# Fetching a feed-forward phase's vectors early, projecting one step later, and rotating three banks

### Which function is being tuned?

```python
q, k, v = split_heads(x @ wq + bq), split_heads(x @ wk + bk), split_heads(x @ wv + bv)
scores = jnp.einsum('bhqd,bhkd->bhqk', q, k) * scaling + attn_bias[:, None, :, :]
ctx = jnp.einsum('bhij,bhjd->bhid', softmax(scores), v)
ctx = ctx.transpose(0, 2, 1, 3).reshape(b, n, d)
x1 = rmsnorm(x + ctx @ wo + bo, alpha1, gamma1)      # alpha * x * rsqrt(mean(x * x) + eps) + gamma
ff = silu(x1 @ w1 + b1) @ w2 + b2
return layernorm(x + rmsnorm(x1 + ff, alpha2, gamma2))
```

### Which lines change?

`load_ahead` moves from batch 14 of the attention to batch 0, behind the fetch of `wo`. In the first feed-forward batch the output projections of batch 1 follow the up steps 9, 10 and 11, and the fourth stands alone behind the loop (with its residual, square and scale); the other batches keep the steps 8 to 11. All projections of that phase take three `ps_x` banks in turn, so tile 3 is the only one that waits for a residual, that of tile 0.

```diff
--- before.py
+++ after.py
@@ -594,6 +594,7 @@
                         for rest in (0, 1):
                             wait_stacked(sp, kind, 1, rest, 0)
                     sp.dma_start(wo_raw, wo.rearrange("(k p) d -> p k d", p=P)).then_inc(wo_loaded, DMA)
+                    load_ahead()
                 if last_but_two:
                     load_first_context(1)
                 if last:
@@ -607,7 +608,6 @@
                 if last_but_one:
                     sp.wait_ge(xT_split, KT * B)
                     shared.load_x1_rows(sp, x, 0)
-                    load_ahead()
                 shared.store_context(sp, ctx_dram, b, 3)
                 if first:
                     for pair in range(2):
@@ -1646,6 +1646,7 @@
 
         CTX_AT = {3: 0, 4: 1, 5: 2}
         WO_AT = {8: 0, 9: 1, 10: 2, 11: 3}
+        WO_AT_FIRST = {9: 0, 10: 1, 11: 2}
 
         block = ctx.enter_context(nc.Block())
 
@@ -1795,6 +1796,7 @@
                 shared.x1T_high(act, ps_x[k], b, k)
 
             def batch(b, first=False, two_more=True, last=False):
+                wo_at = WO_AT_FIRST if first else WO_AT
                 for j in range(JT):
                     act.wait_ge(up_ready, JT * b + j + 1)
 
@@ -1812,8 +1814,10 @@
                         split_chunk(CHUNK_AT[j])
                     if first and j in CTX_AT:
                         shared.context_high(act, ctx_hi, 1, CTX_AT[j])
-                    if not last and j - 1 in WO_AT:
-                        shared.first_square(act, b + 1, WO_AT[j - 1])
+                    if not last and j - 1 in wo_at:
+                        shared.first_square(act, b + 1, wo_at[j - 1])
+                if first:
+                    shared.first_square(act, b + 1, TT - 2)
                 if not last:
                     shared.first_square(act, b + 1, TT - 1)
                 for t in range(TT):
@@ -1843,7 +1847,7 @@
                 nc.vector.tensor_tensor(lo, buf, hi.bitcast(FP32), ALU.subtract).then_inc(chunk_lo, 1)
 
             def first_residual(b, t):
-                shared.first_residual(dve, ps_x[t % 2], b, t)
+                shared.first_residual(dve, ps_x[t % KT], b, t)
 
             def second_residual(b, t):
                 dve.wait_ge(down_ready, TT * b + t + 1)
@@ -1911,12 +1916,15 @@
                         finish(b - 1, TT - 1)
                     if first and j in CTX_AT:
                         shared.context_low(dve, ctx_hi, ctx_lo, 1, CTX_AT[j])
-                    if not last and j - 1 in WO_AT:
-                        first_residual(b + 1, WO_AT[j - 1])
+                    if not last and j - 1 in wo_at:
+                        first_residual(b + 1, wo_at[j - 1])
                         if first and j in CHUNK_AT and CHUNK_AT[j] == 2:
                             split_chunk(2)
-                        if WO_AT[j - 1] > 0:
-                            shared.first_scale(dve, b + 1, WO_AT[j - 1] - 1)
+                        if wo_at[j - 1] > 0:
+                            shared.first_scale(dve, b + 1, wo_at[j - 1] - 1)
+                if first:
+                    first_residual(b + 1, TT - 2)
+                    shared.first_scale(dve, b + 1, TT - 3)
                 if not last:
                     first_residual(b + 1, TT - 1)
                     shared.first_scale(dve, b + 1, TT - 2)
@@ -1969,14 +1977,15 @@
 
             def project_out(b, t):
 
-                if t < 2:
+                if t < KT:
                     wait_past(pe, x1T_lo_done, KT * b)
                 else:
-                    pe.wait_ge(resid1_ready, TT * b + t - 1)
-                shared.project_out(ps_x[t % 2], ctx_hi, ctx_lo, t)
+                    pe.wait_ge(resid1_ready, TT * b + t + 1 - KT)
+                shared.project_out(ps_x[t % KT], ctx_hi, ctx_lo, t)
 
             def batch(b, first=False, two_more=True, last=False):
                 pe.wait_ge(x1T_lo_done, KT * (b + 1))
+                wo_at = WO_AT_FIRST if first else WO_AT
                 for j in range(JT):
 
                     wait_past(pe, hidden_ready, JT * b + j + 1 - BUFS)
@@ -1986,11 +1995,12 @@
                     three_passes(ps_h[j % BUFS][:, :],
                                  [((w1_hi[:, k, cols], w1_lo[:, k, cols]), (x1T_hi[:, k, :], x1T_lo[:, k, :]))
                                   for k in range(KT)], up_ready)
-                    if not last and j in WO_AT:
-                        if WO_AT[j] == 0:
+                    if not last and j in wo_at:
+                        if wo_at[j] == 0:
                             pe.wait_ge(ctx_split, KT * (b + 2))
-                        project_out(b + 1, WO_AT[j])
+                        project_out(b + 1, wo_at[j])
                 if first:
+                    project_out(b + 1, TT - 1)
 
                     pe.wait_ge(chunk_lo, len(CHUNKS))
                     pe.wait_ge(shared.ctx_staged, H * B)
```

### What did one profiled run look like?

The page is one execution under the profiler, slowest core; times in us unless marked ns, Lnnn a source line. Parts: engine busy times, 40 slices in busy tenths (PEclk is TensorE's granted clock), DMA queues, the critical chain, the costliest instruction groups (busy, mean ns, idle before and its releaser), DMA issues. The chain is left out here.

```text
span 1907.8 us, 39560 instructions
## 1 busy us (share of the span) xinstructions
PE 1882.7 (99%) x10336; PEld 1601.6 (84%) x10336; DVE 1334.2 (70%) x2583; ACT 1143.3 (60%) x2059; POOL 1128.9 (59%) x1735
## 2 busy tenths in 40 slices
PE   7999999999999999999999999999999999999998
PEld 6777787777777777777779999999999999999997
DVE  6777777777777777777786666665566665566754
ACT  5777777777777777777784444433444433444432
POOL 4655544655446554465687766667666667756653
PEclk9999999999999999999999999999999999999999
DMA  5545554455454554565552222211222211222101
GB/s 162 144 130 158 151 151 130 135 152 155 136 145 135 150 158 125 150 174 152 162 156 94 89 88 88 81 48 51 84 88 88 81 45 54 84 88 88 39 20 42
DMA packets 118474, 212.26 MB, mean 111 GB/s; under 512 B 19488, under 2 KB 48672, under 8 KB 116512
## 3 DMA queue, kind: packets, MB, share of 16 engines
q1 hardware_dynamic: 118432, 211.77, 36.7%
HBM read 106.83 MB, written 41.94 MB: 78 GB/s over the span
## 5 line engine op out<-in xcount | busy, mean ns | idle before, releaser
L1097 DVE TENSOR_TENSOR pT_lo<-ps_t,pT_hi 128x512 fp32r<-128x512 f32 x512 | 349.1, 687 | 96.0 <-ACT pT_hi L846 94.2
L846 ACT ACTIVATE pT_hi<-ps_t 128x512 fp32r<-128x512 f32 x512 | 303.3, 596 | 141.4 <-PE ps_t L1383 138.0
L839 ACT ACTIVATE probs<-probs,neg_max 128x512 f32<-128x512 f32 x512 | 357.5, 721 | 32.7 <-DVE neg_max L1090 31.7
L1383 PE MATMUL ps_t<-ident,probs 128*128 128x128 f32 x2048 | 311.3, 276 | 7.1 <-DVE pT_lo L1097 4.4
L1383 PEld LDWEIGHTS ps_t<-ident,probs 128*128 128x128 f32 x2048 | 241.5, 140 | 90.6 <-issue 32.4
L1090 DVE CUSTOM_DVE_ANT_0 probs<-ps_s,adj_s 128x512 f32<-128x512 f32 x424 | 278.9, 684 | 54.9 <-PE ps_s L1375 23.1
L1903 DVE TENSOR_TENSOR h_lo<-hidden,h_hi 128x512 fp32r<-128x512 f32 x192 | 171.4, 893 | 166.4 <-ACT h_hi L1810 166.3
L698 POOL CAST tails<-k_wide 16x512 fp32r<-16x512 f32 x384 | 233.9, 609 | 50.6
L2007 PE MATMUL ps_y<-w_hi,h_hi 128*128 128x384 f32 x768 | 258.3, 336 | 0.0
L2007 PE MATMUL ps_y<-w_hi,h_lo 128*128 128x384 f32 x768 | 257.2, 335 | 0.0
L2007 PE MATMUL ps_y<-w_lo,h_hi 128*128 128x384 f32 x768 | 257.1, 335 | 0.0
(11 more groups left out here) (120 smaller groups left out, 4010.5 us busy)
## 6 DMA issues: line engine op xcount, KB each, us to landing
ctx_dram<-ctx_stage SPq DMA_DIRECT2D x128, 224.0 KB
ctx_raw<-ctx_dram SPq DMA_DIRECT2D x15, 1792.0 KB, 7.3
k_wide<-weights_hi SPq DMA_DIRECT2D x188, 96.0 KB, 2.3
q_wide<-weights_lo SPq DMA_DIRECT2D x188, 96.0 KB, 2.3
adj_first<-in_adj SPq DMA_DIRECT2D x30, 512.0 KB, 6.7
adj_s<-in_adj SPq DMA_DIRECT2D x30, 512.0 KB, 6.5
rows<-in_x SPq DMA_DIRECT2D x16, 768.0 KB, 6.1
z<-in_x SPq DMA_DIRECT2D x16, 768.0 KB, 4.7
```

What stands on the lines that cost most here:

```text
L839: nc.scalar.activation(probs[:, at, :], probs[:, at, :], ACT.Exp, scale=-1.0, bias=neg_max[:, at:at + 1]).then_inc(exp_done, 1)
L846: nc.scalar.activation(pT_hi[:, h % 2, qt, :, :], ps_t[qt % 2][:, :].rearrange("p (k i) -> p k i", k=TT), ACT.Copy)\
L1097: nc.vector.tensor_tensor(pT_lo[:, h % 2, qt, :, :].rearrange("p k i -> p (k i)"), ps_t[qt % 2][:, :], pT_hi[:, h % 2, qt, :, :].rearrange ...
L1383: last = nc.tensor.transpose(ps_t[qt % 2][:, kt * P:(kt + 1) * P], probs[:, ring(h, qt), kt * P:(kt + 1) * P], ident[:, :])
```

### What were the times without the change?

| | |
|---|---|
| time, median of 3 runs | 1909.93 us (1909.55 to 1911.77) |
| profiled execution, its own time | 1909.8 us |
| profiled execution, span | 1907.8 us |
| TensorE matmul busy | 1882.7 us (99% of the span) |
| VectorE busy | 1334.2 us (70%) |
| ScalarE busy | 1143.3 us (60%) |
| GpSimd busy | 1128.9 us (59%) |
| granted TensorE clock, mean | 0.999 |

### Did it help?

Run time stayed within half a per cent, down by 0.17%.

The changed kernel takes 1906.72 us (median of 22 runs, 1904.52 to 1908.44) against 1909.78 us for the kernel before on the same chips (22 runs, 1908.62 to 1911.77). The ratio is 0.9983 with a 95% interval of 0.9977 to 0.9989: 3.1 us (0.17%) faster, clear of noise and nearly twice the 1.6 us that the prediction counted. The profiled execution took 1906.72 us with a span of 1904.6 us.

A forecast was written before the change was run, and what follows sets the result against it. The prediction took TensorE, busy for 99% of the span, to set the time. Only the first feed-forward batch's wait counted, the other terms being zero: 1909.9 - 1.6 = 1908.3 us, range 1906.3 to 1909.8 us.

The forecast's parts named there:

- The projection one step later: First feed-forward batch: one more up step of 2.08 us covers the output projection's wait for the low context, saving 1.6 us.
- The bank of the fourth projection: First feed-forward batch: two up steps and two projections, about 7.5 us, should let VectorE empty the first projection's bank.
- The vectors out of batch 14: Border: removing five issues of 0.43 us could at best shorten some of TensorE's 4.4 us of waits; counted zero.
- The vectors into batch 0: Batch 0: the five loads can cost as much as their removal from batch 14 can save; counted zero.
- The strongest rival: Batch 0: five issues and one landing delay operand stacking, adding 7.3 us, giving 1915.6 us; slower by over 0.2%: chance 0.08.

### Why was the prediction right on the first batch and missed half of the gain?

The kernel became 3.1 us faster (1909.78 to 1906.72 us), a gain of 0.17%. TensorE stopped waiting at two places, and they are worth 1.8 us (in the first feed-forward batch) and 1.4 us (in the border, the end of the attention near 935 us); together 3.2 us by the traces. The prediction had only the first. The measured time lies in its range of 1906.3 to 1909.8 us, but no term of the prediction stands for the range's lower part: that the range held it was luck.

**The projection one step later: right, and sized a little low.** The prediction counted on a wait of 1.6 us of the first output projection for the low part of the context, and on one more up step of 2.08 us to cover it. That is what happened: the low context was written 0.37 us before TensorE reached the projection. With this part and the three banks alone the kernel took 1908.13 us against 1909.77. TensorE gained 1.8 us, not 1.6: the profile's wait counts from the modelled end of the matmul before, while matmuls there follow each other every 0.23 us. From start to start the gap was 1010.27 - 1008.30 = 1.97 us, of which 1.97 - 0.23 = 1.74 us are lost. So the listed wait of 1.59 us understates the loss.

**The bank of the fourth projection: right, and it was what the step needed.** The prediction held that two up steps and two projections would leave VectorE time to empty the first bank; the residual of tile 0 ended at 1015.58 us and TensorE wanted the bank at 1017.93. With two banks in turn and all else kept, tile 3 waited 1.50 us for tile 1's residual, the first feed-forward batch gained nothing, and the kernel took 1908.12 us. In the other batches the third bank saved nothing, as predicted: the lead of TensorE (how much earlier a matmul starts than the same matmul of the kernel before) did not grow there in any of the runs.

**The vectors out of batch 14: wrong, and this is the missing half.** The prediction saw that the five loads hold the one queue for 0.43 us each, and counted zero: at best a part of TensorE's 4.4 us of waits for VectorE's transposed parts, over all batches, could go, and in batch 0 as much could come back. It did not ask which of these 18 waits was behind the queue. The longest, 1.0 us, was in the border. The five loads held the queue for 2.46 us (913.29 to 915.75), and what stood behind them was issued 2.5 us later. With the loads moved to batch 0 and nothing else changed, the kernel took 1907.98 us against 1909.77, and TensorE gained 1.4 us at just that point. This shows that the place of the loads in the queue was the cause.

Two transfers carried the delay to TensorE. The adjacency of batch 15 landed after VectorE wanted it: VectorE stood 2.70 us (0.5 us with the loads moved), and TensorE's transposes came 1.2 us late. The store of head 5's context, behind the adjacency, held up ScalarE's staging of the next context tile, and TensorE's next matmul lost the other 0.2 us. By an estimate from the trace's rows either would have cost 1.2 to 1.4 us alone; no run parts them. An earlier store, of head 4's context, was not the path: with the loads put back right ahead of the adjacency and behind that store, VectorE still stood 3.4 us and the kernel took 1908.08 us.

The Trainium skill (DMA: Bandwidth & Descriptors, Issuing engines are not separate DMA queues) says that the time a sequencer takes to initiate a DMA is usually small relative to the DMA itself. For one load this trace agrees: 0.43 us to issue against 3.7 to 4.7 us to land for the five vectors. What cost the time is that five issues stood in one queue ahead of transfers that were waited for.

**The vectors into batch 0: near zero, as counted, with little room.** The strongest rival (the loads hold up the stacking of the next batch's operands, up to 7.3 us) came in one of three profiles with the loads there, and small. Its 5.1 us for a landing mixes the border's alpha load with a later one; the five loads of the border landed in 3.7 to 4.7 us. Before the change the queue had stood idle from 54.9 to 57.9 us, waiting for a context tile, and in the profile of the changed kernel the five loads fit into that gap and cost TensorE nothing. In the profile of the kernel with the loads alone moved, where TensorE had come 1.5 us early and one load held the queue for 2.40 us, ScalarE waited 2.4 us for the stacking and TensorE lost 1.6 us. The median gain with the loads alone moved (1.8 us, where the border gives 1.4) suggests that most executions do not pay this; how many do was not measured.

The sum with both terms is 1909.8 - 1.8 - 1.4 = 1906.6 us, against 1906.72 measured.

### What carries over to other kernels?

A load that nobody waits for still costs the issue time of its queue, and what stands behind it in program order moves by that much, up to the next place where the queue idles: look for every transfer behind it that somebody waits for, and move the load to a place where the queue idles, with some room to spare. A small list of waits on the limiting engine is worth following one by one, the longest first, back through the engines to a queue, before a change near it is counted as zero. Moving a dependent step later in a loop can turn one wait into another at the buffer that it shares; count the buffers for the new order.

### What did the runs show of the hardware?

Executions differ by up to 1.9 us in how far TensorE has come at 48 us, ahead of every edit: in the five profiles of changed kernels its matmuls come earlier than in the profile of the kernel before by -0.1, 0.3, 0.5, 1.5 and 1.8 us there, where the code is the same. Totals of single executions are therefore no measure for parts of 1 to 2 us; how this lead steps at one place in the program is. And an issue on the queue is not of one length: most issues of the five loads took 0.43 us, but the first took 1.07 us in the changed kernel's profile, and in another execution the last held the queue for 2.40 us. All five held it for 2.5 us in batch 14 and for 3.0 to 5.1 us in batch 0; no run here shows why.
